# Causal attention: the row maxima's bfloat16 parts computed by GpSimd instead of VectorE

## The chip, the cores and the metric

One core of one Trainium2 chip runs the whole program in one launch. The metric is the device time of that launch in microseconds. The engines of the core are called TensorE (matmul and transpose), VectorE, ScalarE, GpSimd (POOL in the rows) and SyncE, which issues the DMAs here.

## The reference

Two transformer layers on x of shape (2, 2048, 256) in float32. The first has windowed attention and a feed-forward network, the second has causal attention with relative positions and the same network. The change is in the causal attention:

```
Q, K, V = (x @ W.T).reshape(b, s, 16, 16).transpose(0, 2, 1, 3)   # 16 heads of 16
scores = (Q K^T + Q pek[idx]^T) / 4, idx = clip(k - q, -256, 256) + 256
scores = where(causal, scores, -inf)
attn = softmax(scores)
out = attn V + attn pev[idx]
```

with b = 2, s = 2048. A softmax row needs its maximum before the exponential.

## The kernel before

The program runs six stages one after the other (`hybrid_layer_kernel`): two projections, the windowed attention, two feed-forward stages, and `causal_stage` (prefix `ca` in the rows), which holds the change. Each stage ends with a barrier of all engines.

**Work of the causal stage.** A unit is one head's 128 queries, a head has 16 units, and a group is 4 units (512 queries). A turn handles two heads: 32 units, 8 groups. There are 16 turns. `emit` writes turn 0 out, loops over 14 turns in a hardware loop on each engine (`engine.Fori`, line 1273), and writes the last turn out. Inside a turn every engine has a list written out by hand: for n = 0 to 31 `steps(t, n, ...)` does the pieces that are due, each with its own lag in units (`LAGS`, line 1154). So each engine is one queue in a fixed order, and semaphores with turn-dependent values tie them together.

**The path of a unit.** TensorE makes the unit's scores, in chunks of up to 512 keys, in three PSUM banks `ps_s` (L1736); only the last chunk, the nearest keys (up to 384), is kept. VectorE reduces each far chunk to a maximum (`ca_top`, L1556), adds the position bias to the near chunk and takes its maximum (L1571), and then reduces the chunks' maxima to the unit's negated row maximum `ca_negtop` (L1576). With its lag of 1 ScalarE makes the near exponentials from it (L1681). With a lag of 3 units TensorE transposes them into the PSUM bank `ps_p` (L1751), and VectorE (for units n % 16 = 0 to 7) or ScalarE copies them to `ca_pt` (`copy_turned`, L1354 or L1641).

**The path of a group's maxima.** The far scores are computed a second time, transposed, by a bfloat16 matmul (L1772), with the negated maximum as three extra rows of the contraction: its three bfloat16 parts. `split_max` makes these parts, one unit after the group's last maximum (lag 1, so at n = 4, 8, ..., 28 and, for the last group, n = 0 of the next turn), in four dependent instructions on 128 x 4 elements: high part (L1588), rest (L1592), middle part (L1594), low part (L1596). Each waits for the one before it. VectorE's `steps` puts them between the score chunks of that unit. One unit later (n % 4 = 1) TensorE turns the parts into rows (`spread_max`, L1761) in `ps_p`. It waits for all four steps and for the copy that frees `ps_p`. VectorE (n % 16 = 1 and 5; L1369) or ScalarE (L1641) copies the rows into `ca_qs` (`copy_spread`), for which both the far matmuls of the group and the unit's transposes wait, as these use `ps_p` too. Later steps weigh the values (L1808), copy and turn the sums (L1374, L1823), and combine (L1604 to L1610). GpSimd fills three constant tiles at the start of the stage and does nothing else in it.

At n = 0 VectorE's queue is: one score chunk with its maximum (L1567 fills masked places, then L1571, L1576), the four split steps, `copy_turned` (L1354); at n = 1: a copy of the sums (L1374), the next chunk with its maximum, `copy_spread` (L1369), `copy_turned`.

Of the kernel before, what the change touches and what calls it, by code (L numbers as in the profile page):

```python
# [6 lines left out]
ALU = mybir.AluOpType  # L7
# [5 lines left out]
P = 128  # L13
# [1155 lines left out]
def causal_stage(nc, name, att, qk, v, pek, pev, bias_rows, prob_rows):  # L1169
# [23 lines left out]
    GROUPS = UNITS // 4  # L1193
# [37 lines left out]
    def units(t, m):  # L1231

        return (t + m // UNITS) * UNITS + (m % UNITS + 1)
# [9 lines left out]
    def groups(t, g):  # L1243

        return (t + g // GROUPS) * GROUPS + (g % GROUPS + 1)
# [4 lines left out]
    def head_turns(t, g):  # L1250

        return t + g // GROUPS
# [29 lines left out]
    def group_at(n, what, valid, part=0):  # L1282

        m = n - LAGS[what] - part
        return m // 4 if m % 4 == 3 and valid(m) else None

    with Stage(nc, name) as s:
# [15 lines left out]
        top = s.sb("top", [P, 2, 5])  # L1303
        negtop = s.sb("negtop", [P, SLOTS])
        neg_parts, neg_rest = s.sb("neg_parts", [P, 2, 4, 3], BF16), s.sb("neg_rest", [P, 4])
        rden = s.sb("rden", [P, 2, 4])
        pt = s.sb("pt", [P, PT_AT[GPH], GROUP])
        wt = s.sb("wt", [P, GPH, 2, GROUP])
# [210 lines left out]
        @block.gpsimd  # L1519
        def _(pool):  # L1520
            make_identity(nc, pool, ident, zeroed, ident_ready)
            nc.gpsimd.memset(edge0[:, :], 0.0).then_inc(edges_set, 1)
            nc.gpsimd.memset(edge1[:, :], MASKED).then_inc(edges_set, 1)

        @block.vector
        def _(dve):
            nc.vector.memset(ps_o[:, :], 0.0)

            nc.vector.memset(ks[MAX_ROW:ROWS, :, :], 1.0)
            dve.wait_ge(ident_ready, 1)  # L1530
            nc.vector.tensor_copy(ident_b[:, :], ident[:, :]).then_inc(ident_ready, 1)

            nc.vector.memset(pev_d[:, :, DH:DV], 0.0)
            dve.wait_ge(c_loaded, 64)

            nc.vector.tensor_tensor(pek_d[:, :, :], pek_in[:, :, :], pek0[:, None, :].to_broadcast([P, 2, DH]),
                                    ALU.subtract).then_inc(setup, 1)
            nc.vector.tensor_tensor(pev_d[:, :, 0:DH], pev_in[:, :, :], pev0[:, None, :].to_broadcast([P, 2, DH]),
                                    ALU.subtract).then_inc(setup, 1)
            dve.wait_ge(pek_turned, 1)  # L1540
            nc.vector.tensor_copy(pek_parts[:, 0, :], ps_rw[0:DH, 0, :]).then_inc(setup, 1)
            dve.wait_ge(setup, 3)
            nc.vector.tensor_tensor(pek_rest[:, :], ps_rw[0:DH, 0, :], pek_parts[:, 0, :], ALU.subtract).then_inc(pek_turned, 1)
            dve.wait_ge(pek_turned, 2)
            nc.vector.tensor_copy(pek_parts[:, 1, :], pek_rest[:, :]).then_inc(setup, 1)
            dve.wait_ge(setup, 4)
            nc.vector.tensor_tensor(pek_parts[:, 2, :], pek_rest[:, :], pek_parts[:, 1, :], ALU.subtract).then_inc(setup, 1)

            def score_chunk(t, m, c, valid):

                sl, i = m % SLOTS, m % UNITS_HEAD
                far = far_chunks(i)
                bank, count = score_bank(t, m, c)
                if c < len(far):
                    dve.wait_ge(scored[bank], count)
                    nc.vector.tensor_reduce(top[:, m % 2, c:c + 1], ps_s[:, bank, 0:far[c][1]], AX.X, ALU.max)\  # L1556
                        .then_inc(score_out[bank], 1)
                    return
                keys = min(i + 1, 3) * P
                before = m - SLOTS  # L1560
                if valid(before):

                    dve.wait_ge(turned, units(t, before))
                    dve.wait_ge(p_stored[sl // 2], 16 * pair_use(t, before // 2))
                if keys < NEAR:

                    nc.vector.memset(p[:, sl, 0:NEAR - keys], 0.0)  # L1567
                dve.wait_ge(bias_loaded[sl // 2], 16 * pair_use(t, m // 2))
                dve.wait_ge(scored[bank], count)
                nc.vector.memset(spare[:, :], 0.0)  # L1570
                nc.vector.tensor_tensor_reduce(out=p[:, sl, NEAR - keys:NEAR], in0=ps_s[:, bank, 0:keys],  # L1571
                                               in1=bias[:, sl, NEAR - keys:NEAR], scale=1.0, scalar=-3e38,
                                               op0=ALU.add, op1=ALU.max, accum_out=top[:, m % 2, c:c + 1])\
                    .then_inc(score_out[bank], 1)
                dve.wait_ge(score_out[bank], count)
                nc.vector.tensor_reduce(negtop[:, sl:sl + 1], top[:, m % 2, 0:c + 1], AX.X, ALU.max, negate=True)\  # L1576
                    .then_inc(neg_done, 1)

            def split_max(t, g, step, valid):

                neg = negtop[:, 4 * (g % 2):4 * (g % 2) + 4]
                part = lambda n: neg_parts[:, g % 2, :, n]
                if step == 0:
                    dve.wait_ge(neg_done, units(t, 4 * g + 3))
                    if valid(4 * (g - 2)):

                        dve.wait_ge(spread_done, groups(t, g - 2))
                    nc.vector.tensor_copy(part(0), neg).then_inc(neg_split, 1)  # L1588
                    return
                dve.wait_ge(neg_split, head_turns(t, g) * (4 * GROUPS) + (4 * (g % GROUPS) + step))  # L1590
                if step == 1:
                    nc.vector.tensor_tensor(neg_rest[:, :], neg, part(0), ALU.subtract).then_inc(neg_split, 1)  # L1592
                elif step == 2:
                    nc.vector.tensor_copy(part(1), neg_rest[:, :]).then_inc(neg_split, 1)  # L1594
                else:
                    nc.vector.tensor_tensor(part(2), neg_rest[:, :], part(1), ALU.subtract).then_inc(neg_split, 1)  # L1596

            def combine(t, g):

                k, gi = head_of(g), g % GPH  # L1600
                tiles = 3 if gi == 0 else 4
                dve.wait_ge(o_back, groups(t, g))
                view = ps_p[:, :].rearrange("p (i c x) -> p i x c", i=4, x=CT)[:, :, 0:DV, 0:tiles]
                nc.vector.tensor_reduce(osum[:, g % 2, :, :], view, AX.X, ALU.add).then_inc(o_summed, 1)  # L1604
                dve.wait_ge(o_summed, groups(t, g))
                nc.vector.reciprocal(rden[:, g % 2, :], osum[:, g % 2, :, DH]).then_inc(inverted, 1)
                dve.wait_ge(inverted, groups(t, g))
                if gi == 0:
                    dve.wait_ge(head_stored[k], 16 * head_turns(t, g))
                nc.vector.tensor_tensor(oh[:, k, 4 * gi:4 * gi + 4, :], osum[:, g % 2, :, 0:DH],  # L1610
                                        rden[:, g % 2, :, None].to_broadcast([P, 4, DH]), ALU.mult).then_inc(o_done[k], 1)

            def steps(t, n, valid):
                jw = pair_at(n, "turn_w", valid)
                if jw is not None and n % UNITS_HEAD in VECTOR_W:
                    copy_w(dve, nc.vector.tensor_copy, t, jw, valid)
                g = group_at(n, "copy_o", valid)
                if g is not None and n % UNITS_HEAD in VECTOR_O:
                    copy_o(dve, nc.vector.tensor_copy, t, g)
                m = n - LAGS["turn"]  # L1620
                chunks = len(far_chunks(n % UNITS_HEAD)) + 1 if n >= 0 and valid(n) else 0
                split, back = group_at(n, "split", valid), group_at(n, "combine", valid)
                for c in range(max(4, chunks)):
                    if c < chunks:
                        score_chunk(t, n, c, valid)
                    if c < 4 and split is not None:
                        split_max(t, split, c, valid)
                    if c == 0 and back is not None:
                        combine(t, back)
                    g = group_at(n, "spread", valid)  # L1630
                    if c == 0 and g is not None and n % UNITS_HEAD in VECTOR_SPREAD:
                        copy_spread(dve, nc.vector.tensor_copy, t, g)
                if valid(m) and n % UNITS_HEAD in VECTOR_TURNED:
                    copy_turned(dve, nc.vector.tensor_copy, t, m, valid)

            emit(dve, steps)

        @block.scalar
# [277 lines left out]
```

## Time and profile before

| | |
|---|---|
| Median of 3 runs | 3189.51 us (3189.05 to 3190.66) |
| The profiled execution | 3190.95 us, its span 3189.2 us |
| Busy TensorE, VectorE, ScalarE, GpSimd | 2598.3, 1785.8, 1562.6, 105.8 us (81%, 56%, 49%, 3%) |
| Mean granted TensorE clock | 0.926 of full speed |

The profile is one execution. Its rows name an engine (PE is TensorE's matmul, DVE VectorE, ACT ScalarE, POOL GpSimd; a q behind the name is the engine's sequencer), a line of the kernel, what is written and read, and times in us from the start of the span. An idle time in brackets is that of the engine ahead of the instruction, with what ended it; "issue" means that nothing in the profile ended it. In the groups by line the last numbers are busy us, mean ns of one, and idle us. In busy time by stretch, each engine's busy us and its count of instructions follow the length of the stretch, in the order TensorE, its weight loads, VectorE, ScalarE, GpSimd; then the granted clock, the DMA share and GB/s.

### The profile page before, as it was taken

Reading aid. Unit: us, or ns where it says so; the run is one execution under the profiler, and the core shown is the slowest. Engines: PE = TensorE matmul, PEld = TensorE weight load, DVE = VectorE, ACT = ScalarE, POOL = GpSimd, SP = SyncE. Lnnn points to the kernel's source line nnn. Section 1 sums busy time; section 2 is a strip of 40 time slices with the busy share of each in tenths; the row PEclk is TensorE's granted clock in tenths of the full one; section 3 lists DMA queues with packets and bytes.
Section 4 is the critical chain, followed back from the end, with each engine's and each line's share of the span. In section 5 each row is a group of like instructions: output and inputs, shape, how many; then the busy total and the mean of one; then the engine's idle time right before and its main releaser. Section 6 shows DMA issues by size and latency. Waiting matters only on the chain. (4 is left out here: it accounts for less than half of the span.)

```text
span 3189.2 us, 57166 instructions
## 1 busy us (share of the span) xinstructions
PE 2598.3 (81%) x17253; PEld 1414.3 (44%) x17316; DVE 1785.8 (56%) x5645; ACT 1562.6 (49%) x3228; POOL 105.8 (3%) x110
## 2 busy tenths in 40 slices
PE   7477676999793887888888888888888878869998
PEld 4244354666552433333333333333333333337776
DVE  6366565222173776676676667667667666722222
ACT  3255454333242665565566556565556556533332
POOL 3200000000031000000000000000000000000000
PEclk9788787999896999999999899999999999989999
DMA  6887875311164776776676676676767667651110
GB/s 186 167 102 115 104 115 98 94 40 46 44 193 147 220 217 200 214 208 206 198 219 201 183 220 202 200 212 203 211 192 225 193 197 226 195 143 34 40 26 20
DMA packets 471980, 498.84 MB, mean 156 GB/s; under 512 B 114996, under 2 KB 431848, under 8 KB 471784
## 3 DMA queue, kind: packets, MB, share of 16 engines
q1 hardware_dynamic: 471784, 496.63, 58.4%
q8 instruction: 74, 1.21, 0.2%
q14 instruction: 122, 1.00, 0.1%
HBM read 276.27 MB, written 220.21 MB: 156 GB/s over the span
## 5 line engine op out<-in xcount | busy, mean ns | idle before, releaser
L1556 DVE TENSOR_REDUCE ca_top<-ca_ps_s 128x1 f32<-128x512 f32 (+3 forms) x896 | 503.9, 585 | 211.6 <-PE ca_ps_s L1736 207.9
L1736 PE MATMUL ca_ps_s<-ca_ks,ca_qs 96*128 96x512 bf16 (+3 forms) x1408 | 428.4, 345 | 93.3 <-DVE ca_top L1556 77.6
L1667 ACT ACTIVATE ca_pt<-ca_ps_f 128x512 f32<-128x512 f32 (+3 forms) x896 | 432.1, 521 | 114.9 <-PE ca_ps_f L1772 111.0
L1808 PE MATMUL ca_ps_o<-ca_pt,ca_vh 128*17 128x512 f32 (+3 forms) x2560 | 374.0, 564 | 0.0
L1751 PE MATMUL ca_ps_p<-ca_ident,ca_p 128*128 128x128 f32 x1440 | 279.5, 302 | 113.5 <-ACT ca_qs L1641 82.2
L1751 PEld LDWEIGHTS ca_ps_p<-ca_ident,ca_p 128*128 128x128 f32 x1440 | 160.7, 146 | 426.1 <-issue 297.3
L1772 PE MATMUL ca_ps_f<-ca_qs,ca_ks 99*128 99x512 bf16 (+3 forms) x896 | 300.6, 356 | 51.2 <-ACT ca_pt L1667 47.8
L1681 ACT ACTIVATE ca_p<-ca_p,ca_negtop 128x384 f32<-128x384 f32 (+2 forms) x512 | 301.4, 589 | 18.7 <-DVE ca_negtop L1576 18.7
L1641 ACT ACTIVATE ca_pt<-ca_ps_p 128x384 f32<-128x384 f32 x256 | 125.6, 490 | 358.5 <-PE ca_ps_p L1751 358.1
L1571 DVE CUSTOM_DVE_ANT_0 ca_p<-ca_ps_s,ca_bias 128x384 f32<-128x384 f32 (+2 forms) x512 | 271.0, 529 | 44.7 <-issue 44.2
L1641 ACT ACTIVATE ca_r_sb<-ca_ps_rw 128x512 f32<-128x512 f32 x256 | 151.6, 592 | 212.1 <-PE ca_ps_rw L1709 209.4
L1736 PEld LDWEIGHTS ca_ps_s<-ca_ks,ca_qs 96*128 96x128 bf16 x1408 | 138.0, 100 | 210.0 <-DVE ca_top L1556 126.2
L1354 DVE COPY ca_pt<-ca_ps_p 128x384 f32<-128x384 f32 (+2 forms) x256 | 130.0, 508 | 170.6 <-PE ca_ps_p L1751 168.5
L1723 PE MATMUL ca_ps_rw<-ca_ident,ca_w 128*128 128x128 f32 x1024 | 162.4, 283 | 7.0 <-DMA ca_w<-prob_rows 4.8
L1772 PEld LDWEIGHTS ca_ps_f<-ca_qs,ca_ks 99*128 99x128 bf16 x896 | 87.9, 101 | 138.7 <-ACT ca_pt L1667 109.7
L1641 ACT ACTIVATE ca_wt<-ca_ps_rw 128x512 f32<-128x512 f32 x192 | 114.2, 595 | 65.1 <-PE ca_ps_rw L1723 65.0
L1051 ACT ACTIVATE wa_pt<-wa_ps_p 128x512 f32<-128x512 f32 x128 | 76.4, 597 | 142.3 <-PE wa_ps_p L1103 142.3
L1002 DVE TENSOR_REDUCE wa_top<-wa_ps_s 128x4 f32<-128x512 f32 x128 | 88.5, 691 | 99.3 <-PE wa_ps_s L1092 96.2
L1808 PE MATMUL ca_ps_o<-ca_wt,ca_pev_d 128*17 128x512 f32 x512 | 139.9, 600 | 0.0
L1092 PE MATMUL wa_ps_s<-wa_ks,wa_qs 96*64 96x128 bf16 x1024 | 58.2, 240 | 92.4 <-DMA wa_ks<-qk_a 69.0
L1723 PEld LDWEIGHTS ca_ps_rw<-ca_ident,ca_w 128*128 128x128 f32 x1024 | 125.5, 147 | 15.3 <-issue 10.6
L1709 PE MATMUL ca_ps_rw<-ca_pek_s,ca_qs 96*128 96x256 bf16 x512 | 104.8, 288 | 22.5 <-DMA ca_pek_s<-ca_pek_parts 11.0
(208 smaller groups left out, 3804.6 us busy)
## 6 DMA issues: line engine op xcount, KB each, us to landing
ca_bias<-bias_rows SPq DMA_DIRECT2D x256, 384.0 KB, 4.3
prob_rows<-ca_p SPq DMA_DIRECT2D x256, 384.0 KB, 4.4
bias_rows<-ca_r_sb SPq DMA_DIRECT2D x256, 256.0 KB, 4.0
ca_w<-prob_rows SPq DMA_DIRECT2D x256, 256.0 KB, 4.0
wa_ks<-qk_a SPq DMA_DIRECT2D x48, 288.0 KB, 19.1
qk_a<-pa_parts SPq DMA_DIRECT2D x32, 384.0 KB, 2.6
wa_qs<-qk_a SPq DMA_DIRECT2D x48, 256.0 KB, 17.1
qk_b<-pb_parts SPq DMA_DIRECT2D x32, 384.0 KB, 2.7
```

The source lines that it names most:

```text
L1354: copy(pt[:, b0:b0 + blocks, (i % 4) * P:(i % 4 + 1) * P], ps_p[:, 0:blocks * P].rearrange("p (b q) -> p b q", q=P))\
L1556: nc.vector.tensor_reduce(top[:, m % 2, c:c + 1], ps_s[:, bank, 0:far[c][1]], AX.X, ALU.max)\
L1571: nc.vector.tensor_tensor_reduce(out=p[:, sl, NEAR - keys:NEAR], in0=ps_s[:, bank, 0:keys], in1=bias[:, sl, NEAR - keys:NEAR], scale=1.0, ...
L1641: return nc.scalar.activation(out, in_, ACT.Copy)
L1667: nc.scalar.activation(pt[:, PT_AT[g % GPH] + b, q0:GROUP], ps_f[:, bank, q0:GROUP], ACT.Exp)\
L1681: nc.scalar.activation(row, row, ACT.Exp, bias=negtop[:, sl:sl + 1]).then_inc(expd[sl], 1)
L1709: last = nc.tensor.matmul(ps_rw[:, u, :], qs[0:STACK, k, (i + u) * P:(i + u + 1) * P], pek_s[:, :], start=True, stop=True)
L1723: last = nc.tensor.transpose(ps_rw[:, u, c * P:(c + 1) * P], w[:, j % PAIR_SLOTS, u, c * P:(c + 1) * P], ident[:, :])
L1736: nc.tensor.matmul(ps_s[:, bank, 0:keys], qs[0:STACK, k, i * P:(i + 1) * P], ks[0:STACK, k, k0:k0 + keys], start=True, stop=True).then_inc ...
L1751: last = nc.tensor.transpose(ps_p[:, b * P:(b + 1) * P], p[:, m % SLOTS, (3 - blocks + b) * P:(4 - blocks + b) * P], ident[:, :])
L1772: nc.tensor.matmul(ps_f[:, bank, q0:GROUP], ks[:, k, b * P:(b + 1) * P], qs[:, k, gi * GROUP + q0:(gi + 1) * GROUP], start=True, stop=True ...
L1808: done = nc.tensor.matmul(ps_o[ct * CT:ct * CT + DV, q0:GROUP], left, right[:, q0:GROUP], start=n < tiles, stop=n >= len(parts) - tiles, s ...
```

## The change

The four split steps move from VectorE's queue to GpSimd's. GpSimd gets its own walk over the turns, with a hardware loop, in which only these steps stand. The two conversions, copies on VectorE, become additions of a tile of zeros (`nothing`, filled once) with a bfloat16 result. The semaphores and their values are the same. In VectorE's `steps` the loop over places runs over the unit's chunks alone.

```diff
--- before.py
+++ after.py
@@ -1303,6 +1303,7 @@
         top = s.sb("top", [P, 2, 5])
         negtop = s.sb("negtop", [P, SLOTS])
         neg_parts, neg_rest = s.sb("neg_parts", [P, 2, 4, 3], BF16), s.sb("neg_rest", [P, 4])
+        nothing, nothing_set = s.sb("nothing", [P, 4]), s.sem("nothing_set")
         rden = s.sb("rden", [P, 2, 4])
         pt = s.sb("pt", [P, PT_AT[GPH], GROUP])
         wt = s.sb("wt", [P, GPH, 2, GROUP])
@@ -1521,6 +1522,35 @@
             make_identity(nc, pool, ident, zeroed, ident_ready)
             nc.gpsimd.memset(edge0[:, :], 0.0).then_inc(edges_set, 1)
             nc.gpsimd.memset(edge1[:, :], MASKED).then_inc(edges_set, 1)
+            nc.gpsimd.memset(nothing[:, :], 0.0).then_inc(nothing_set, 1)
+            pool.wait_ge(nothing_set, 1)
+
+            def split_max(t, g, step, valid):
+
+                neg = negtop[:, 4 * (g % 2):4 * (g % 2) + 4]
+                part = lambda n: neg_parts[:, g % 2, :, n]
+                if step == 0:
+                    pool.wait_ge(neg_done, units(t, 4 * g + 3))
+                    if valid(4 * (g - 2)):
+
+                        pool.wait_ge(spread_done, groups(t, g - 2))
+                    nc.gpsimd.tensor_tensor(part(0), neg, nothing[:, :], ALU.add).then_inc(neg_split, 1)
+                    return
+                pool.wait_ge(neg_split, head_turns(t, g) * (4 * GROUPS) + (4 * (g % GROUPS) + step))
+                if step == 1:
+                    nc.gpsimd.tensor_tensor(neg_rest[:, :], neg, part(0), ALU.subtract).then_inc(neg_split, 1)
+                elif step == 2:
+                    nc.gpsimd.tensor_tensor(part(1), neg_rest[:, :], nothing[:, :], ALU.add).then_inc(neg_split, 1)
+                else:
+                    nc.gpsimd.tensor_tensor(part(2), neg_rest[:, :], part(1), ALU.subtract).then_inc(neg_split, 1)
+
+            def steps(t, n, valid):
+                g = group_at(n, "split", valid)
+                if g is not None:
+                    for step in range(4):
+                        split_max(t, g, step, valid)
+
+            emit(pool, steps)
 
         @block.vector
         def _(dve):
@@ -1576,25 +1606,6 @@
                 nc.vector.tensor_reduce(negtop[:, sl:sl + 1], top[:, m % 2, 0:c + 1], AX.X, ALU.max, negate=True)\
                     .then_inc(neg_done, 1)
 
-            def split_max(t, g, step, valid):
-
-                neg = negtop[:, 4 * (g % 2):4 * (g % 2) + 4]
-                part = lambda n: neg_parts[:, g % 2, :, n]
-                if step == 0:
-                    dve.wait_ge(neg_done, units(t, 4 * g + 3))
-                    if valid(4 * (g - 2)):
-
-                        dve.wait_ge(spread_done, groups(t, g - 2))
-                    nc.vector.tensor_copy(part(0), neg).then_inc(neg_split, 1)
-                    return
-                dve.wait_ge(neg_split, head_turns(t, g) * (4 * GROUPS) + (4 * (g % GROUPS) + step))
-                if step == 1:
-                    nc.vector.tensor_tensor(neg_rest[:, :], neg, part(0), ALU.subtract).then_inc(neg_split, 1)
-                elif step == 2:
-                    nc.vector.tensor_copy(part(1), neg_rest[:, :]).then_inc(neg_split, 1)
-                else:
-                    nc.vector.tensor_tensor(part(2), neg_rest[:, :], part(1), ALU.subtract).then_inc(neg_split, 1)
-
             def combine(t, g):
 
                 k, gi = head_of(g), g % GPH
@@ -1619,12 +1630,10 @@
                     copy_o(dve, nc.vector.tensor_copy, t, g)
                 m = n - LAGS["turn"]
                 chunks = len(far_chunks(n % UNITS_HEAD)) + 1 if n >= 0 and valid(n) else 0
-                split, back = group_at(n, "split", valid), group_at(n, "combine", valid)
-                for c in range(max(4, chunks)):
+                back = group_at(n, "combine", valid)
+                for c in range(max(1, chunks)):
                     if c < chunks:
                         score_chunk(t, n, c, valid)
-                    if c < 4 and split is not None:
-                        split_max(t, split, c, valid)
                     if c == 0 and back is not None:
                         combine(t, back)
                     g = group_at(n, "spread", valid)
```

## Rows read from the trace of the kernel before

**Rows 1.** Busy time by engine in 200 us of the causal stage
```profile
2200.00:2400.00 200.00, 164.58 (x1036) 75.14 (x1036) 136.93 (x483) 117.01 (x245) 0.00 (x0) 0.95 0.67 199
```

**Rows 2.** Groups by line on VectorE: the costliest of the four split steps
```profile
L1594 DVE CAST ca_neg_parts<-ca_neg_rest 128x4 bf16<-128x4 f32 x128 | 22.1, 173 | 2.2
```

**Rows 3.** Waits of 1000 to 2830 us: total us, times, longest us
```profile
PE ca_ps_p L1761 <- DVE ca_pt L1354: 44.5, 15, 4.2
DVE ca_p L1567 <- issue: 56.4, 15, 5.3
```

**Rows 4.** Timeline of VectorE at a back edge: start, us, instruction, idle before
```profile
1906.39 0.27 DVE L1567 MEMSET ca_p<- 128x256 f32 x1 [4.37 <-issue]
1906.92 0.15 DVE L1576 TENSOR_REDUCE ca_negtop<-ca_top 128x1 f32<-128x1 f32 x1
1907.11 0.17 DVE L1588 CAST ca_neg_parts<-ca_negtop 128x4 bf16<-128x4 f32 x1
1907.90 0.56 DVE L1354 COPY ca_pt<-ca_ps_p 128x384 f32<-128x384 f32 x1
1909.77 0.70 DVE L1369 CAST ca_qs<-ca_ps_p 3x512 bf16<-3x512 f32 x1
```

**Rows 5.** Timeline of TensorE at the same back edge
```profile
1908.51 0.59 PE L1761 MATMUL ca_ps_p<-ca_ident_b,ca_neg_parts 128*3 128x128 bf16 x4 [3.26 <-DVE ca_pt L1354]
1910.52 0.90 PE L1751 MATMUL ca_ps_p<-ca_ident,ca_p 128*128 128x128 f32 x3 [0.99 <-DVE ca_qs L1369]
1911.35 1.91 PE L1808 MATMUL ca_ps_o<-ca_pt,ca_vh 128*17 128x512 f32 x8
```

**Rows 6.** Line L1273, the loop's own instructions, in the whole run: VectorE's branch
```profile
L1273 DVEq COMPARE_BRANCH  x14: 55/63/68, 1222.8 to 2690.2; - x14
```

**Rows 7.** The same line from 1901.95 to 1907 us
```profile
L1273 DVEq COMPARE_BRANCH  x1: 63/63/63, 1902.0 to 1902.0; - x1
L1273 DVEq FUSED_REGOPS  x1: 74/74/74, 1906.1 to 1906.1; - x1
L1273 ACTq COMPARE_BRANCH  x1: 45/45/45, 1902.7 to 1902.7; - x1
L1273 ACTq FUSED_REGOPS  x1: 50/50/50, 1902.9 to 1902.9; - x1
```

**Rows 8.** VectorE's next idle time after the split, in units 4, 8, 12, 16
```profile
1923.64 0.42 DVE L1354 COPY ca_pt<-ca_ps_p 128x256 f32<-128x256 f32 x1 [1.15 <-PE ca_ps_p L1751]
1936.43 1.20 DVE L1556 TENSOR_REDUCE ca_top<-ca_ps_s 128x1 f32<-128x512 f32 x2 [0.88 <-PE ca_ps_s L1736]
1949.54 1.91 DVE L1556 TENSOR_REDUCE ca_top<-ca_ps_s 128x1 f32<-128x512 f32 x3 [1.82 <-PE ca_ps_s L1736]
1962.56 0.56 DVE L1354 COPY ca_pt<-ca_ps_p 128x384 f32<-128x384 f32 x1 [0.51 <-PE ca_ps_p L1751]
```

**Rows 9.** TensorE in unit 12: its wait for a score bank
```profile
1945.84 0.34 PE L1736 MATMUL ca_ps_s<-ca_ks,ca_qs 96*128 96x384 bf16 x1 [0.54 <-DVE ca_top L1556]
```

**Rows 10.** Unit 15's row maximum on VectorE, and the spread that needs it
```profile
1959.79 0.16 DVE L1576 TENSOR_REDUCE ca_negtop<-ca_top 128x1 f32<-128x5 f32 x1
...
1963.18 0.38 PE L1761 MATMUL ca_ps_p<-ca_ident_b,ca_neg_parts 128*3 128x128 bf16 x4
```

**Rows 11.** GpSimd's two-input groups, its shortest fill, a wait on itself
```profile
L216 POOL TENSOR_TENSOR pb_parts<-pb_rest,pb_parts 128x512 bf16<-128x512 f32 x32 | 36.6, 1155 | 75.5 <-ACT pb_parts L325 75.5
L988 POOL TENSOR_TENSOR wa_xb<-wa_xg,wa_bo 128x1024 f32<-128x1024 f32 x8 | 18.8, 2351 | 359.2 <-DMA wa_xg<-in_x 359.2
L1908 POOL MEMSET const-float32-1.0<- 128x1 f32 x1 | 0.1, 98 | 0.0
L88 POOL TENSOR_SCALAR_AFFINE_SELECT pa_ident<-pa_ident 128x128 f32<-128x128 f32 x1 | 0.3, 292 | 0.2 <-POOL pa_ident L86 0.2
```

**Rows 12.** TensorE and its granted clock (after the count) behind that back edge
```profile
1908.50:1914.50 6.00, 5.00 (x22) 0.50 0.28 89
```

**Rows 13.** DMA queue of instruction fetches, from branch to branch, 1902 to 2014.4 us
```profile
q14 instruction: 6, 0.05, 0.1%
```

## The prediction

> **What bounds the kernel now.** I read four views: busy time by stretch, to see which engine is full; the waits, to see whose work ends TensorE's idle time; the timeline around the split, to see what it delays; and the loop's own instructions, to explain what the timeline shows. In the causal stage TensorE is busy 165 of 200 us and VectorE 137 [rows 1]. So TensorE sets the pace wherever it has work, and a VectorE instruction is worth something only where TensorE stands still for it. That is why the 512 split instructions on 128 x 4, at most 22.1 us a step [rows 2] and some 85 us in all, aren't the gain: the reader has to find the groups in which the split lies between a VectorE event and a waiting TensorE.
>
> The waits name one place. TensorE waits 44.5 us for a copy of the turned probabilities ahead of the spread of the maxima, in 15 waits of up to 4.2 us; VectorE has 15 idle times, 56.4 us, before its first fill in a unit, ended by nothing but "issue" [rows 3]. The timeline of one such place shows both. VectorE stands still for 4.37 us, then does unit 0's last chunk and its maximum, the four split steps from 1907.11 to 1907.90, and only then the copy [rows 4]. TensorE has waited 3.26 us and starts the spread when the copy ends; its next transposes wait 0.99 us for VectorE's copy of the spread rows [rows 5], which stands further down the same queue [rows 4]. The still time is the jump back of VectorE's loop: its branch is at 1902.0 and its next instruction of any kind at 1906.1, while ScalarE needs 1902.7 to 1902.9 [rows 7]. VectorE executes that branch 14 times [rows 6]; 16 turns are one ahead of the loop, 14 in it, one behind it, so 13 branches jump back and the last falls through.
>
> **The change part by part.** *Four steps leave VectorE.* At a back edge everything between the 4.37 us and the copy of the spread rows is one VectorE queue. What the removal takes out is 1907.90 - 1907.11 = 0.79 us [rows 4], with the issue gaps. Group 7's maxima were written before the branch, so GpSimd can have split them while VectorE stands still. The copy then starts at 1907.11, the spread at 1907.72, the transposes at about 1909.7. Saved: 13 x 0.79 = **10.3 us**. Late next is still the same copy; the stall itself stays.
>
> *The other 115 groups: nothing.* In units 4 and 16 VectorE reaches its copy early and idles 1.15 and 0.51 us for TensorE's transposes; behind units 8 and 12 it idles 0.88 and 1.82 us for the next scores [rows 8]. Four steps less makes these idle times 0.7 to 0.8 us longer. The pattern repeats in units 20, 24 and 28. Unit 12 deserves a second look, as TensorE waits 0.54 us there for a score bank [rows 9]. But its fourth chunk needs the bank of the unit's first, and VectorE's queue has that reduction ahead of the first split step. I take nothing; the upper bound is one split step, 0.2 us, in units 12 and 28 of 16 turns: 6 us. The cover is that idle time. Were it gone, the steps would count 0.8 us a group again.
>
> *Four steps and their waits come to GpSimd.* No row shows a GpSimd instruction on 4 columns. Its two-input instruction takes 1155 ns on 512 columns and 2351 on 1024, so nearly all of it is per column; its shortest fill takes 98 ns, a select on 128 columns 292, and a wait on its own instruction 0.2 us [rows 11]. So a step lies between 0.1 and 0.3 us, with 0.2 for the wait, and the chain of four between 1.2 and 2.0 us; I take 1.6. Its cover: unit 15's maximum is ready at 1959.95 and its spread starts at 1963.18 [rows 10], 3.23 us, the shortest distance that I found; at a back edge it is from before the branch at 1902.0 to the spread at 1907.72, 5.7 us. Cost zero, as long as the chain stays under 3.23 us. GpSimd does nothing else in the stage (0.00 busy [rows 1]), so behind its waits for the maxima and for the spread two groups back only its own next group is queued, and TensorE alone waits for it. Its loop jumps back too; even with VectorE's 4.1 us this falls between groups 6 and 7, which are an eighth of a turn of 112.5 us apart, 14 us (the turn is from branch to branch, the stretch of [rows 13]).
>
> *The zeroed tile, its fill and its wait* stand at the head of GpSimd's stage, behind the masks that SyncE waits for: 0.1 us [rows 11] beside VectorE's setup, on no path. No DMA is added, moved or removed, and SyncE's queue is as before.
>
> Sum: -10.3 us. The profiled execution took 3190.95 us (its span is 3189.2), so it would take 3180.7; the median of the runs is 1.44 us below it, which gives 3179.2. Bounds of this sum: 13 x 0.6, should the copy start a little later than 1907.11 for its own waits, and 13 x 0.79 + 6 for unit 12: 7.8 to 16.5 us.
>
> TensorE's clock can add to that. Behind this wait it works at half clock for 6 us, in which it is busy 5.00 [rows 12]. If the shorter wait left the clock up, at most half of the 5.00 would go, 2.5 us an edge. I don't count it: the wait only shrinks from 3.26 to 2.47 us, which is still long beside the 0.99 us that follows it [rows 5].
>
> **The rivals.** *The clock stays up behind the back edge.* For it: the wait shrinks by a quarter. Against it: 2.47 us of it and all of the 0.99 us remain. Price 13 x 2.5 = 32 at most, on top of 10.3: about 3150 to 3165. Chance 0.1.
>
> *The stall goes altogether*, since VectorE's loop becomes small enough to jump back without a fetch. For it: ScalarE's loop jumps back without a gap [rows 7], and between two VectorE branches 6 instruction packets, 0.05 MB, are fetched [rows 13]. Against it: in 200 us VectorE executes 483 instructions and ScalarE 251 [rows 1]; the change takes 4 x 8 in a turn of 112.5 us, some 57 of the 483, so the loop stays much nearer to the size that stalls. Price: 44.5 us of waits [rows 3] and up to 32 of clock: 3113 to 3145. Chance 0.08. The Trainium skill has a rule on this (Runtime: NRT & Kernel Launch, Instruction fetch mechanics): most engines hold 32 KiB of instructions in two blocks of 16 KiB, and a taken branch to outside of them waits for a fetch; by it the outcome would hang on where the shortened loop begins in a block. That the six packets are some 50 KB, more than 32 KiB, agrees with it for the loop of before.
>
> *Nothing measurable.* The time saved at the edge is lost behind it: the fetch stalls range up to 5.3 us [rows 3], and their mean over 13 edges can move by 0.5 us when the code moves, 6.5 us; or the copy finds another wait. 3183 to 3190. Chance 0.15.
>
> *Slower: the GpSimd chain is late.* Place: TensorE's wait for the split ahead of each spread. It decides from 3.23 us [rows 10]. At 1 us a step the chain takes 4.0 and is 0.77 late; if half of the 112 groups away from back edges feel it, 43 us less the 10.3 make 3222 (3265 if all do). For it: all four steps are dependent, each with a wait, and no row shows one so small. Against it: the 98 ns fill and the 0.2 us wait. Chance 0.07. The Trainium skill speaks against this change here (GPSIMD Engine Reference, section 4.1, Engine selection): GpSimd is about twice as slow on two inputs, so elementwise work belongs on VectorE. By twice VectorE's 173 ns a step would be an estimated 0.35 us, and with the waits the chain 2.2 us, still covered.
>
> That the steps don't leave VectorE's queue can't be: the diff moves them whole.
>
> **How the numbers follow.** Forecast 0.6, clock 0.1, no stall 0.08, nothing measurable 0.15, slower 0.07. The predicted time is the forecast's, 3179. Its own range is 3173 to 3182. The range of the text, 3150 to 3190, takes in the clock case and the unmeasurable one and leaves out the vanished stall and the late chain. A measurement of this kernel can tell about 0.2%, 6.4 us, from no change. Of the forecast nearly all lies beyond that: 0.55, with clock and stall 0.73. Same: 0.15 and the forecast's lower end, 0.2. Slower: 0.07.
>
> **What the profile of the changed kernel would show.** Right: at 13 back edges VectorE's stall still about 4.2 us, its copy directly behind the maximum; TensorE's waits for that copy 44.5 - 10.3 = 34 us; VectorE's idle time for transposes and scores longer by some 75 us; GpSimd 512 instructions more, of 0.1 to 0.3 us; no TensorE wait for GpSimd. Wrong: a TensorE wait ended by the split (late chain); a stall under 1 us; a granted clock of 1.0 behind the edges; VectorE instructions in the stage that take longer than before.

## The result and the profile after

The changed kernel takes 3174.3 us in the median of 5 runs (3170.9 to 3180.2), the kernel before 3189.05 us beside it (5 runs, 3187.4 to 3190.7). The ratio is 0.9958, with a 95% interval of 0.9944 to 0.9973: faster by 13 us, the interval 9 to 18. The ratios here and below come from all runs of both kernels, so they differ a little from the ratios of the medians. The profiled execution took 3180.23 us with a span of 3178.5 us, at the slow end of these runs. In a later comparison, e11 below, the same kernel gave a ratio of 0.9973 (0.9960 to 0.9987). The mean of the two ratios is 0.9966, some 11 us.

First the stretch that stands for the stage:

```profile
2200.00:2400.00 200.00, 165.62 (x1040) 76.73 (x1043) 131.16 (x427) 117.56 (x247) 11.50 (x56) 0.94 0.67 198
```

The four groups by line that GpSimd has gained:

```profile
L1537 POOL TENSOR_TENSOR ca_neg_parts<-ca_negtop,ca_nothing 128x4 bf16<-128x4 f32 x128 | 26.5, 207 | 1675.5 <-DVE ca_negtop L1606 1675.5
L1541 POOL TENSOR_TENSOR ca_neg_rest<-ca_negtop,ca_neg_parts 128x4 f32<-128x4 f32 x128 | 25.6, 200 | 10.0
L1543 POOL TENSOR_TENSOR ca_neg_parts<-ca_neg_rest,ca_nothing 128x4 bf16<-128x4 f32 x128 | 26.5, 207 | 10.0
L1545 POOL TENSOR_TENSOR ca_neg_parts<-ca_neg_rest,ca_neg_parts 128x4 bf16<-128x4 f32 x128 | 26.4, 206 | 10.0
```

VectorE executes 56 instructions less in the 200 us than in [rows 1] and is busy 5.8 us less; TensorE is as full as before. A step takes GpSimd 0.20 to 0.21 us and the gap to the next is 10.0 / 128 = 0.078 us, so the chain takes 4 x 0.205 + 3 x 0.078 = 1.05 us.

The waits of the same stretch as [rows 3], with two lines more:

```profile
PE ca_ps_p L1770 <- DVE ca_pt L1355: 34.2, 15, 3.2
DVE ca_p L1597 <- issue: 56.9, 15, 5.1
DVE ca_top L1586 <- PE ca_ps_s L1745: 241.9, 202, 3.2
PE ca_ps_p L1832 <- DVE ca_pt L1355: 0.6, 4, 0.2
```

TensorE's wait for the copy ahead of the spread has gone from 44.5 to 34.2 us, with VectorE's stalls (its idle time at the jump back) as long as before. Two of the 15 waits are not at back edges: one in turn 0 (2.8 us before, 2.2 now) and a short one in the last turn. The 13 at back edges sum to 41.5 us before and 31.8 now. VectorE itself now idles longer for scores: 241.9 us, where the kernel before had 207.9 (204 times). The last line, TensorE's wait ahead of the turn of the sums, had no forecast. In the kernel before, it reads 5.0 us in 32 waits:

```profile
PE ca_ps_p L1823 <- DVE ca_pt L1354: 5.0, 32, 0.2
```

This view leaves out idle times under 0.15 us, and these 32 are 0.155 us each, just above it. With the short ones, TensorE idles 8.1 us ahead of L1823 before and 4.6 us ahead of L1832 now: each wait is some 0.07 us shorter, 3.5 us together, and the 28 that the view no longer lists have shrunk to less than 0.15 us and not to nothing.

Here is a back edge on VectorE and on TensorE, to be held against [rows 4] and [rows 5], and the loop's own instructions against [rows 7]:

```profile
1901.37 0.27 DVE L1597 MEMSET ca_p<- 128x256 f32 x1 [4.64 <-issue]
1901.90 0.15 DVE L1606 TENSOR_REDUCE ca_negtop<-ca_top 128x1 f32<-128x1 f32 x1
1902.09 0.56 DVE L1355 COPY ca_pt<-ca_ps_p 128x384 f32<-128x384 f32 x1
...
1903.96 0.70 DVE L1370 CAST ca_qs<-ca_ps_p 3x512 bf16<-3x512 f32 x1
```

```profile
1902.71 0.39 PE L1770 MATMUL ca_ps_p<-ca_ident_b,ca_neg_parts 128*3 128x128 bf16 x4 [2.75 <-DVE ca_pt L1355]
...
1904.71 0.90 PE L1760 MATMUL ca_ps_p<-ca_ident,ca_p 128*128 128x128 f32 x3 [1.35 <-DVE ca_qs L1370]
```

```profile
L1273 DVEq COMPARE_BRANCH  x1: 63/63/63, 1896.7 to 1896.7; - x1
L1273 DVEq FUSED_REGOPS  x1: 74/74/74, 1901.1 to 1901.1; - x1
```

The copy begins 0.19 us behind the start of the maximum, where 0.98 us lay between them before. The split of this group is elsewhere now, right behind the last maximum of the turn before, and done at 1897.96, 3.4 us ahead of the end of VectorE's stall:

```profile
1896.90 0.21 POOL L1537 TENSOR_TENSOR ca_neg_parts<-ca_negtop,ca_nothing 128x4 bf16<-128x4 f32 x1 [13.48 <-DVE ca_negtop L1606]
...
1897.75 0.21 POOL L1545 TENSOR_TENSOR ca_neg_parts<-ca_neg_rest,ca_neg_parts 128x4 bf16<-128x4 f32 x1
```

### The profile page after: what moved, and what is told of

The parts are those of the page before. It is cut to its first block and busy times, and to the rows that moved or that the text cites. A ratio compares the mean times of both kernels' runs of the same rounds, so it can differ in the third digit from the quotient of the medians.

```text
span 3178.5 us, 57477 instructions
## 1 busy us (share of the span) xinstructions
PE 2602.4 (82%) x17253; PEld 1419.7 (45%) x17316; DVE 1723.7 (54%) x5133; ACT 1563.6 (49%) x3228; POOL 211.1 (7%) x623
## 5 line engine op out<-in xcount | busy, mean ns | idle before, releaser
L1586 DVE TENSOR_REDUCE ca_top<-ca_ps_s 128x1 f32<-128x512 f32 (+3 forms) x896 | 496.9, 585 | 247.5 <-PE ca_ps_s L1745 241.9
L1745 PE MATMUL ca_ps_s<-ca_ks,ca_qs 96*128 96x512 bf16 (+3 forms) x1408 | 429.3, 346 | 92.6 <-DVE ca_top L1586 77.2
L1355 DVE COPY ca_pt<-ca_ps_p 128x384 f32<-128x384 f32 (+2 forms) x256 | 130.0, 508 | 188.4 <-PE ca_ps_p L1760 187.0
L1537 POOL TENSOR_TENSOR ca_neg_parts<-ca_negtop,ca_nothing 128x4 bf16<-128x4 f32 x128 | 26.5, 207 | 1675.5 <-DVE ca_negtop L1606 1675.5
```

Source lines behind the costliest of these rows:

```text
L1355: copy(pt[:, b0:b0 + blocks, (i % 4) * P:(i % 4 + 1) * P], ps_p[:, 0:blocks * P].rearrange("p (b q) -> p b q", q=P))\
L1745: nc.tensor.matmul(ps_s[:, bank, 0:keys], qs[0:STACK, k, i * P:(i + 1) * P], ks[0:STACK, k, k0:k0 + keys], start=True, stop=True).then_inc ...
```

## The experiments

Every kernel ran beside the kernel before on its chip. For e1 to e4 that kernel took 3186.49 us, for e5 to e8 3186.63 us, for e9 to e11 3188.71 us (medians). All ratios are to it.

**e1: only the group at the back edge moves.** The groups named in the tuple are split by GpSimd, the others stay in VectorE's queue. Where the split passes from one engine to the other, e1 and e2 also wait for the group before, and VectorE has a tile of its own for the rest (`neg_rest_v`).

```diff
+        neg_rest_v = s.sb("neg_rest_v", [P, 4])
+        ON_POOL = (7,)
...
-                if g is not None:
+                if g is not None and g % GROUPS in ON_POOL:
```

> Only the split of group 7, which falls behind the loop's jump back, is on GpSimd; the other seven stay on VectorE. Theory (the gain is made at the 13 back edges alone): all of it is here, 10 us or about 0.997 of before, and TensorE's waits for the copy ahead of the spread fall from 44.5 to about 34 us. Rival (VectorE has less to do everywhere, each group counts alike): an eighth of the 15 us measured, 2 us, 0.9994.

Measured: 3182.0 us (12 runs), ratio 0.9981, interval 0.9969 to 0.9994, so 6.0 us faster, between 1.9 and 9.9.

```profile
PE ca_ps_p L1799 <- DVE ca_pt L1357: 38.8, 15, 3.5
DVE ca_p L1601 <- issue: 60.6, 15, 5.4
PE ca_ps_p L1861 <- DVE ca_pt L1357: 5.0, 32, 0.2
```

TensorE's wait is 5.7 us shorter than the 44.5 of [rows 3], and VectorE's stalls in this profile are 4.2 us longer than the 56.4 there. Taken over the 13 back edges alone, VectorE's stalls exceed TensorE's waits by 14.4 us in the kernel before (56.0 less 41.5), by 24.6 in the changed kernel (56.5 less 31.8) and by 24.6 in e1 (60.2 less 35.6). So at the edges e1 does all that the whole change does, 10.2 us or 0.78 us an edge. The time by itself tells less: its interval, 1.9 to 9.9, just leaves out the theory's 10 us and just takes in the rival's 2. The wait ahead of L1861, the turn of the sums, is still 5.0 us.

**e2: the reverse.** The seven other groups move, the back edge's stays: `ON_POOL = (0, 1, 2, 3, 4, 5, 6)`.

> The complement: seven groups on GpSimd, the split of group 7 on VectorE. Theory: no gain, 0.999 to 1.001 of before, although VectorE loses 448 of the 512 instructions; TensorE's waits for the copy stay at 44 to 45 us. Rival (each group counts alike): seven eighths of 15 us, 13 us, 0.996.

Measured: 3192.05 us (12 runs), ratio 1.0011, interval 0.9997 to 1.0026: not faster.

```profile
PE ca_ps_p L1799 <- DVE ca_pt L1357: 45.7, 15, 3.8
PE ca_ps_s L1774 <- DVE ca_top L1590: 82.4, 117, 1.7
PE ca_ps_p L1861 <- DVE ca_pt L1357: 0.6, 4, 0.2
```

Moving 112 of 128 groups buys no time, and the rival's 13 us are excluded: the wait at the edges is back at 45.7 us. This kernel has most of the shorter waits ahead of the sums (0.6 in this view), but its wait for score banks is 82.4 us, where the kernel before has 77.6 and the changed kernel 77.2. Whether the wait that e2 adds between the engines does this is not shown. So the two runs don't add up to the whole change (6 and -3.5 us against 11). What they show is that the seven eighths bring nothing without the eighth at the back edge, and that the eighth brings a gain alone.

```diff
-        with engine.Fori(1, turns - 1) as t:
+        hinted = engine.engine == mybir.EngineType.DVE
+        with nc.Fori(1, turns - 1, engines=[engine.engine], hint_back_edge=hinted) as t:
```

> The kernel before, with one prefetch hint at the top of VectorE's loop body that names its jump back. Theory (VectorE's 4.1 us is the fetch of the loop's first instructions): the issue stalls fall from 56.4 us to under 5, TensorE's waits for the copy from 44.5 to under 6, and with part of the low clock behind the edges the time falls by 40 to 65 us, to 3125 to 3150. Rival (the stall is something else, such as the loop's register work, or the fetch can't be brought forward): no change, or under 5 us.

> The changed kernel with the same hint. Theory (moving the split pays only while VectorE is late at the back edge): once the stall is gone the copy waits for TensorE and the split is hidden again, so this kernel and the kernel before with the hint lie within 4 us of each other, both 3125 to 3150. Rival (GpSimd's share brings something of its own): this one is 10 us or more below the other.

Measured (5 runs each): e3 3122.0 us, 3 us under the range expected, ratio 0.9801 (0.9776 to 0.9825); e4 3111.9 us, ratio 0.9772 (0.9748 to 0.9795). The loop's instructions on VectorE at a back edge of e3, and its waits:

```profile
L1274 DVEq COMPARE_BRANCH  x1: 68/68/68, 1868.8 to 1868.8; - x1
L1274 DVEq BRANCH_PREFETCH_HINT  x1: 39/39/39, 1869.3 to 1869.3; - x1
```

```profile
PE ca_ps_p L1762 <- DVE ca_pt L1355: 3.0, 2, 2.8
DVE ca_p L1568 <- issue: 0.5, 2, 0.3
PE ca_ps_p L1824 <- DVE ca_pt L1355: 5.0, 32, 0.2
PE ca_ps_p L1762 <- DVE ca_neg_parts L1597: 3.3, 1, 3.3
DVE ca_spare L1571 <- issue: 4.2, 1, 4.2
```

From the branch to the next instruction are now 0.5 us instead of 4.1 [rows 7]. At the 13 back edges the stalls and TensorE's waits are gone, and there the four split steps, still on VectorE in e3, no longer delay a waiting TensorE. The last two rows are one new stall in the last turn, which ends 32 us behind the loop's last branch, and the wait that it causes. So 44.5 us of waits have become 6.3.

As far as the traces show, what VectorE stands still for is a fetch of instructions. In each of the 13 stalls of the kernel before one packet of the queue q14 starts, 1.8 to 3.3 us behind the branch; at e3's 13 jumps none does. From 1902.0 to 1904.5 us in the kernel before:

```profile
q14 instruction: 1, 0.01, 0.8%
```

The busy time of the whole causal stage, for the kernel before and for e3 (the same 9378 matmul records), shows the second half of the gain:

```profile
983.00:2824.50 1841.50, 1493.91 (x9378) 678.82 (x9378) 1242.02 (x4362) 1075.71 (x2241) 0.78 (x4) 0.94 0.68 202
```

```profile
981.00:2755.00 1774.00, 1461.81 (x9378) 677.20 (x9378) 1242.77 (x4362) 1075.49 (x2241) 0.64 (x4) 0.96 0.71 209
```

The stage is 67.5 us shorter. 32.1 us of that is TensorE's busy time for the same matmuls, at a granted clock of 0.96 instead of 0.94; the other 35.4 us is idle time. The clock is won at the edges: in the 6 us behind the spread it is 1.0 (2.4 GHz) at all 13 of e3, where the kernel before has 0.54 in the mean, near 1.2 GHz, and the first 22 matmuls there take 3.3 us instead of 5.3. e4 was 10 us below e3, more than expected, while their runs overlap (3118.7 to 3130.8 and 3104.3 to 3121.6); e8 to e10 take that up.

**e5 and e6: how far is GpSimd's chain from deciding?** The last step is done 8 times more (`EXTRA`) in e5 and 16 times more in e6, with the same result, and TensorE waits for the last of them.

```diff
+            def lengthen(t, g, again):
+                pool.wait_ge(neg_split, head_turns(t, g) * ((4 + EXTRA) * GROUPS) + ((4 + EXTRA) * (g % GROUPS) + 4 + again))
+                nc.gpsimd.tensor_tensor(neg_parts[:, g % 2, :, 2], neg_rest[:, :], neg_parts[:, g % 2, :, 1], ALU.subtract).then_inc(neg_split, 1)
...
-                pe.wait_ge(neg_split, head_turns(t, g) * (4 * GROUPS) + (4 * (g % GROUPS) + 4))
+                pe.wait_ge(neg_split, head_turns(t, g) * (12 * GROUPS) + (12 * (g % GROUPS) + 12))
```

> The changed kernel with GpSimd's chain of four steps behind each group's maxima repeated to twelve steps (the first split done three times over, same values). By the changed kernel's profile a step takes 0.205 us and the gap to the next 0.078 us, so the chain goes from 1.06 to 3.3 us. The time from the maximum to the spread matmul that needs the parts is 3.2 to 4.2 us in the median of the eight places of the loop (5.6 behind the back edge). My theory, that only the chain's place on TensorE's path counts and GpSimd's busy time counts for nothing: within 0 to +8 us of the changed kernel's 3174, with few and short waits of TensorE that GpSimd ends. The rival, that a busier GpSimd by itself slows VectorE or TensorE (a shared port or queue): 256 times 4 more instructions, 210 us more of GpSimd, would show in the mean of VectorE's own instructions and cost over 20 us.

> The same with twenty steps: 5.6 us, 1.3 to 2.4 us later than the spread matmul wants the parts in seven of the eight places. My theory: 112 groups times 1.3 to 2.4 us, less what TensorE's own waits for VectorE take up of it (about 77 us of waits for the score maxima stand elsewhere in the loop), so +60 to +200 us on the changed kernel's 3174, and TensorE's waits ahead of the spread matmul are ended by GpSimd's neg_parts. The slower rival of the prediction, that the chain is already near to deciding at four steps, would show as a rise in proportion from e5 on (over +20 us there). If neither run moves the time, the cover is far longer than the trace suggests.

Measured: e5 3176.3 us (8 runs), ratio 0.9973 (0.9960 to 0.9986), the time of the changed kernel. e6 3520.1 us (4 runs), ratio 1.1054 (1.1034 to 1.1074). The wait in question, in e5 and in e6:

```profile
PE ca_ps_p L1778 <- POOL ca_neg_parts L1551: 9.3, 20, 2.2
```

```profile
PE ca_ps_p L1778 <- POOL ca_neg_parts L1551: 287.4, 127, 4.5
```

A chain of 12 x 0.206 + 11 x 0.078 = 3.3 us is late in only 20 of 128 groups, and 1024 more GpSimd instructions in the stage slow nobody: VectorE's 3850 instructions are busy for 1179.13 us in e5's stage, in the changed kernel's for 1180.78. The rival of a busy GpSimd that costs the others something falls. At 5.6 us nearly every group is late, by 287.4 / 127 = 2.3 us. That e6 costs 344 us more than e5, not the 60 to 200 that I expected, has a part that I had left out. The stages of the changed kernel and of e6:

```profile
980.00:2816.00 1836.00, 1500.03 (x9378) 685.20 (x9378) 1180.78 (x3850) 1076.90 (x2241) 105.98 (x517) 0.93 0.69 202
```

```profile
982.00:3153.00 2171.00, 1681.16 (x9378) 745.73 (x9378) 1187.54 (x3850) 1080.55 (x2241) 525.09 (x2565) 0.84 0.58 171
```

TensorE's idle time grows from 336.0 to 489.8 us, by 154, since the late chain takes the place of other waits. Its busy time grows by 181 us for the same matmuls, as the granted clock falls from 0.93 to 0.84. The lower clock costs more than the added idle time.

**e7 and e8: the form of a wait.** Ahead of VectorE's copy (L1354 before, L1355 after) stand two waits: for the group's buffer to be free, and for the transposes. In the kernel before the second is mostly an instruction of its own (EVENT_SEMAPHORE); in the changed kernel this is rare, and the copy itself carries the wait. The instructions of the second wait's line on VectorE's sequencer, before and after:

```profile
L1352 DVEq EVENT_SEMAPHORE  x192: 21/21/21, 1075.1 to 2808.7; - x192
```

```profile
L1353 DVEq EVENT_SEMAPHORE  x24: 21/21/21, 1072.2 to 2799.8; - x24
```

e7 is the kernel before with the two waits swapped for VectorE, e8 the same with the hint.

```diff
-            group_read(engine, t, g, valid)
-            engine.wait_ge(turned, units(t, m))
+            if engine.engine == mybir.EngineType.DVE:
+                engine.wait_ge(turned, units(t, m))
+                group_read(engine, t, g, valid)
+            else:
+                group_read(engine, t, g, valid)
+                engine.wait_ge(turned, units(t, m))
```

> The kernel before, with one thing changed: VectorE's copy of the turned probabilities waits for the turned transposes first and for the freed buffer second. In the kernel before, most of these copies have their wait for the transposes as an instruction of its own ahead of the copy; in the changed kernel the copy itself carries it and starts 0.07 us sooner behind the transposes, and TensorE's wait ahead of the next turn's output matmul fell from 5.0 to 0.6 us. Theory that this form of the wait is the cause of those 4.4 us: the wait falls to about 0.6 us and the kernel takes 3 to 5 us less than the kernel before (ratio 0.9985 to 0.9990). Rival, that the removed split is the cause: the wait stays at 5.0 us and the time is the same.

> The kernel before with the hint at VectorE's back edge (as in e3) and the swapped order of the two waits (as in e7). e3 gave 3122.0 and the changed kernel with the hint (e4) 3111.9. Theory that about 4 us of these 10 are the form of the wait and the rest TensorE's clock and the time ahead of the stage, which no edit here chooses: 3114 to 3120. If the time stays at 3122, the wait's form is worth nothing; if it falls to 3112, it is all of the gap.

Measured: e7 3182.65 us (11 runs), ratio 0.9987 (0.9978 to 0.9996), 4 us faster with the split where it was. Ahead of the turn of the sums TensorE now idles 4.3 us with the short ones, no wait of it over 0.15 us being for this copy, and the wait at the back edge stays:

```profile
PE ca_ps_p L1765 <- DVE ca_pt L1358: 44.9, 14, 4.0
```

So this part of the gain comes from the form of the wait: 3.8 of the 8.1 us went here and 3.5 in the changed kernel. The absence of the split isn't needed for it. e8: 3120.6 us, ratio 0.9785 (0.9769 to 0.9801), 0.6 us above the range expected and 8.7 us above e4, so it left open whether the form of the wait is any part of that gap.

**e9 to e11: the same chip for both.** e9 is the kernel of e4, e10 that of e8, e11 the changed kernel.

> The changed kernel with the hint once more, beside the kernel of e8 on the same chip. e4 gave 3111.9 and e8 3120.6 on different chips; of the 8.7 us between them the profiles show 3.9 us ahead of the stage, which no edit touches, and 9 us of TensorE's busy time at the lower clock. Theory that with the stall gone the split's place is worth nothing: this kernel and the one of e8 lie within 5 us of each other here. Rival, that the split on GpSimd frees TensorE of something in every group: it is again 8 us or more below.

> The kernel of e8 once more, the partner of e9: the kernel before with the hint and the swapped waits. Theory: within 5 us of e9. Rival: 8 us or more above it.

> The changed kernel itself on this chip, beside the kernel before, to size the parts: 10.3 us of shorter waits behind the back edges and 4.4 us ahead of the output matmuls make 14.7 us, a ratio of 0.9954, if nothing of it is given back. e7 had 4.0 us of the second part alone. A ratio near 0.9970 would say that a part is given back by the clock.

Measured: e9 3121.3 us, ratio 0.9782 (0.9763 to 0.9801); e10 3119.2 us, 0.9776 (0.9759 to 0.9794); e11 3179.1 us, 0.9973 (0.9960 to 0.9987). With the hint, the kernel with the split on GpSimd and the one with it on VectorE lie 2 us apart, the second one ahead, so the 10 and 8.7 us by which e4 lay below the others didn't come again. Once VectorE doesn't stall at the back edges, no worth of the split's place can be measured. The two intervals reach 5 to 6 us to either side, so a few us aren't excluded: e10 still has one wait of 2.1 us for the split, at the stall in its last turn, and e9 has none. The best kernel of the study is either of them, some 2.2% below the kernel before. For e11 a ratio of 0.9954 was to say that nothing of the shorter waits is given back, and one near 0.9970 that the clock takes a part. Its 0.9973 is the second case by that reading, but the 0.9954 was reckoned from 4.4 us for the form of the wait, where the idle times give 3.5, and from stalls of the same length. In its profile the wait for the copy is 36.7 us, with stalls of 59.5:

```profile
PE ca_ps_p L1770 <- DVE ca_pt L1355: 36.7, 15, 3.7
DVE ca_p L1597 <- issue: 59.5, 15, 5.6
```

## Why the prediction was right, and where it missed

**The size.** Forecast were 3179 us and a gain of 10.3; measured were 3174.3, and 11 us in the mean of the two comparisons. That is inside the range, but the closeness is in part luck. Waits worth 10.3 + 3.5 = 13.8 us went away in the profile after, and 7.8 + 3.5 = 11.3 us in that of e11, where the two comparisons give 13 and 9 us. The second term was in no step of mine, and longer stalls hid a part of the first.

**The back edge.** The step holds: the copy stands directly behind the maximum, and an edge waits 0.78 us less for the same stall, where 0.79 was forecast. That the total also comes out at 44.5 - 34.2 = 10.3 us is chance: 9.7 of it are at the 13 edges, whose stalls were 0.5 us longer together, and 0.6 at a place in turn 0 that the sum left out. Behind e1's edges 5.7 us of wait went, and the run gained 6.0. The difference to 10.3 is in the length of the stalls, which differs from execution to execution: 56.9 and 59.5 us in the two profiles of the changed kernel (after and e11), 60.6 in e1 and 57.0 in e2. The prediction put that scatter, 6.5 us, into a rival and not into the forecast's own range, which belonged there.

**The other 115 groups.** "Nothing" holds for the steps' duration: e2 moves 112 groups and gains nothing, and e9 against e10 shows no gain for all 128 once the stall is out. It missed what else the removal did. With other waits in VectorE's queue the program for the copy of L1355 was built differently, and TensorE's waits behind it became some 0.07 us shorter, 3.5 us together. e7 shows that about this much (4 us, 1 to 7) can be had without the change. VectorE's longer idle time was forecast at 75 us and is 34.0 us for scores and 18.5 for transposes (168.5 to 187.0), 52.5 in all. The steps that left were 62 us of busy time (1785.8 to 1723.7), where the 85 us of the prediction, added up step by step, also hold what overlaps with other VectorE work.

**The GpSimd chain.** Covered, as forecast, and shorter: 1.05 us where I took 1.6. The step of 0.1 to 0.3 us is 0.205, the wait between two steps 0.078 and not 0.2. The Trainium skill (GPSIMD Engine Reference, section 4.1, Engine selection) has two-input work about twice as slow on GpSimd. Here the two steps with two inputs take 0.200 and 0.206 us, where VectorE took 0.155 and 0.169 for them, a fifth to a third more, and the measurement decides. The cover of 3.23 us [rows 10] was near the truth: e5's chain of 3.3 us is late in 20 groups and e6's of 5.6 in nearly all. The price of this rival was too low, though. It counted 43 us for 56 groups late by 0.77, a wait and no clock; e6 lost 181 us of busy time beside 154 us of idle time.

**The clock.** No gain from it shows behind the edge. In the 6 us behind the spread the granted clock at the edge above is 0.55, near its lower level (1.2 GHz, 0.5) and little above the 0.50 of [rows 12]. In the mean of 13 edges it is 0.54 before and 0.55 after, and 0.59 in e11, with e7 at 0.56. Over the stage TensorE was busy 1500.03 us instead of 1493.91. e7's profile has 1486.24 with the same waits at its edges as before. So profiles of nearly the same work differ by 8 us in this, and whether the change gives something back through the clock stays open.

**The vanished stall.** The loop did get shorter, and it stalls as before. From branch to branch there are 5 instruction packets where [rows 13] has 6:

```profile
q14 instruction: 5, 0.04, 0.1%
```

The price of the rival was right. 44.5 us of waits and up to 32 of clock were put down for it, 3113 to 3145; e3, which removes the 13 stalls with nothing else changed, came to 3122.0, with 38.2 us less of these waits and 32.1 less busy time. By the Trainium skill (Runtime: NRT & Kernel Launch, Instruction fetch mechanics) a taken branch to outside the two blocks of 16 KiB that an engine holds waits for a fetch, and the trace agrees that each stall holds one. By size the prediction's reading doesn't stand: it took six packets, some 50 KB, for the loop, but from branch to branch the trace has 446 VectorE instructions before and 394 after. At the page's 256 to a block these are an estimated 29 and 25 KB, both less than two blocks, so what a turn fetches isn't the loop's size. No run here shows from which length on, or from which place in a block, a loop stalls. The prediction also gave ScalarE 251 instructions in 200 us; [rows 1] has 245, which changes nothing.

## What to carry to other kernels

Work that leaves a busy engine is worth what a waiting bottleneck engine sees of it: list the places where that engine waits behind the queue, and multiply those, not the instruction count. When a stall makes the place, price the removal of the stall first: here it was 64 us for two lines, against 11 us for moving work past it, and with it gone no worth of moving the work could be measured. Price a wait added to TensorE with its clock: in e6 the whole cost came to more than twice the growth in idle time. And ask of a view what it leaves out: 28 waits that seemed to vanish had only become 0.07 us shorter.

## What the hardware showed unexpectedly

With the hint, the loop's length matters in another way. Instruction packets on q14 from 1000 to 2700 us, in e3 and in e4:

```profile
q14 instruction: 82, 0.67, 0.2%
```

```profile
q14 instruction: 17, 0.14, 0.0%
```

The kernel before fetches 91 in that stretch and the changed kernel 78 without the hint. In e4 the shortened loop, 395 VectorE instructions from branch to branch with the hint, is hardly fetched again at all; the longer one of e3, 447, is fetched anew each turn. e9 and e10 repeat it, with 16 and 82 packets. Both jump back without a stall, in 0.5 us (e3) and 0.2 us (e9), and e9 and e10 show no difference in time. By the two blocks of 16 KiB and 256 instructions a block that the Trainium skill has (Runtime: NRT & Kernel Launch, Instruction fetch mechanics), 447 instructions are an estimated 29 KB and 395 are 25 KB, so that by size both could stay; the trace agrees for the shorter one alone. No run here tells why the longer one doesn't stay, nor why the shorter one stalls at each jump without the hint. The hint isn't free either: each of the five runs with it has one stall of 2.7 to 4.2 us in the last turn that the kernels before and after don't have.

The form of a semaphore wait is worth about 0.07 us at a copy that TensorE waits for. The copy starts 0.32 us into its idle time where the wait is an instruction of its own, 0.26 or 0.25 us where the copy carries it. Two copies in the same unit of the turn, before and after:

```profile
1929.71 0.56 DVE L1354 COPY ca_pt<-ca_ps_p 128x384 f32<-128x384 f32 x1 [0.32 <-PE ca_ps_p L1751]
```

```profile
1925.39 0.56 DVE L1355 COPY ca_pt<-ca_ps_p 128x384 f32<-128x384 f32 x1 [0.26 <-PE ca_ps_p L1760]
```
